# Key and value projections back to back, mixing in the same step, and seven PSUM banks as one pool

### Which function is being tuned?

```python
q = shape(query_states @ wq, T)          # 8 batches, 128 rows, 16 heads of 32
k = shape(key_value_states @ wk, S)      # 2048 context rows
v = shape(key_value_states @ wv, S)
scores = jnp.einsum('bhtd,bhsd->bhts', q, k) + bias
weights = jax.nn.softmax(scores, axis=-1)
attn = jnp.einsum('bhts,bhsd->bhtd', weights, v)
return attn @ wo
```

### Which lines change?

`bank_plan` gives out seven banks to all products of the main walk (turned scores, K, V, the table of the bias, the turned rows, the queries, the spread maxima, the output product, scores, sums), each time the bank that was given out longest ago; `wait_for` waits for the reader of the bank's last product. On TensorE the V projection follows the K projection at once, the scores come after all projections and small products, and `mix` handles the same step as `scores_turned` (none where a batch's first turned scores are made, two in the step after it). The output product stands ahead of the scores. ScalarE copies V within the step, and takes the exponent and the copy of K ahead of the split of the context. VectorE adds the residual in the step of the output product, after the maxima.

```diff
@@ -82,36 +82,66 @@
     return min(t - 1, 2 * (t - FIRST_SCORES))
 
 
-def ring_plan():
-
-    place, user, last, count = {}, {}, {}, 0
+def of_batches(t, first):
+
+    i = t - first
+    return i // (C * G) * G + i % (C * G) if i >= 0 and i % (C * G) < G else None
+
+
+def bank_plan():
+
+    place, user = {}, {}
+    last = {at: ("none", 0) for at in range(POOL_BANKS)}
+    stamp = {at: -1 for at in range(POOL_BANKS)}
     for t in range(STEPS):
-        turn = [("st", HG * (t - LAG) + j) for j in range(HG) if 0 <= t - LAG < LAST_T]
-        turn += [("s", HG * a + j) for a in SCORES_EARLY.get(t, ()) for j in range(HG)]
+        main = t < LAST_T
+        ring = range(POOL_BANKS if main else RING_BANKS)
+        side = ring if main else (RING_BANKS,)
+        turn = [(("st", HG * (t - LAG) + j), ring) for j in range(HG) if 0 <= t - LAG < LAST_T]
+        if main:
+            turn += [(("k", t), ring), (("v", t), ring)]
+        elif t - LAST_T < TAIL_JOBS:
+            turn.append((("job", t - LAST_T), (RING_BANKS + 1,)))
+        if t == 0:
+            turn.append((("table", 0), ring))
         if t in TURN_AT:
-            turn.append(("h", TURN_AT[t]))
-        if FIRST_SCORES <= t <= LAST_T:
-            turn += [("s", HG * main_scores(t) + j) for j in range(HG)]
-        for key in turn:
-            at = count % RING_BANKS
+            turn.append((("h", TURN_AT[t]), ring))
+        i = of_batches(t, SHIFT_STEP)
+        if i is not None and i < B * G:
+            turn.append((("spread", i), side))
+        if t == STD_STEP + 1:
+            turn += [(("x", b), ring) for b in range(B)]
+        if 0 <= t - Q_STEP < B:
+            turn.append((("q", t - Q_STEP), ring))
+        i = t - WO_STEP
+        if i >= 0 and i % (C * G) == 0 and i // (C * G) < B - 1:
+            turn.append((("out", i // (C * G)), side))
+        for a in list(SCORES_EARLY.get(t, ())) + [main_scores(t)] * (FIRST_SCORES <= t <= LAST_T):
+            turn += [(("s", HG * a + j), ring) for j in range(HG)]
+        i = of_batches(t, TOTAL_STEP)
+        if i is not None and i < (B - 1) * G:
+            turn.append((("sum", i), side))
+        for n, (key, banks) in enumerate(turn):
+            at = min(banks, key=lambda x: stamp[x])
             place[key] = at
-            user[key] = last.get(at, ("none", 0))
+            user[key] = last[at]
             last[at] = key
-            count += 1
+            stamp[at] = 64 * t + n
     return place, user
 
 
-RING_PLACE, RING_USER = ring_plan()
-
-
-def ring_st(u, j):
-
-    return RING_PLACE["st", HG * u + j]
-
-
-def ring_s(a, j):
-
-    return RING_PLACE["s", HG * a + j]
+POOL_BANKS = 7
+PLACE, USER = bank_plan()
+
+
+def mixes(t):
+
+    u = t - LAG
+    if t > LAST_T:
+        return [u - 1] if u - 1 < LAST_T else []
+    if u < 0 or u % (C * G) == 0:
+        return []
+    return [u - 1, u] if u % (C * G) == 1 else [u]
 
 
...
@@ -622,10 +654,6 @@
                 high_weights(1)
                 for t in range(STEPS):
                     n, g = divmod(t, G)
-                    if 1 <= t <= LAST_T:
-                        keep_v(t - 1)
-                    if n < B * C - 1:
-                        high_part(n + 1, g)
                     if t == LAST_T:
                         keep_shift((B - 1) * G + G - 2)
                     if 0 <= t - LAG < LAST_T:
@@ -637,6 +665,10 @@
                     if t == LAST_T - 1:
                         item_high(0, 0)
                         item_high(0, 1)
+                    if n < B * C - 1:
+                        high_part(n + 1, g)
+                    if t < LAST_T:
+                        keep_v(t)
                     if t in TURN_AT:
                         high_h(TURN_AT[t])
...
@@ -764,7 +796,8 @@
                     dve.wait_ge(wo_mm, b + 1)
                     dve.wait_ge(x_in, 16 * (b + 1))
                     dst = x_row[:] if b < LAST else x_res[:, b, :]
-                    dve.tensor_tensor(dst, misc[:], x_row[:], ALU.add).then_inc(x_done, 1)
+                    src = home("out", b) if b < LAST else misc
+                    dve.tensor_tensor(dst, src[:], x_row[:], ALU.add).then_inc(x_done, 1)
 
                 def rates():
...
@@ -927,7 +960,7 @@
                         invert(i // (C * G) * G + i % (C * G))
                         if i % (C * G) == G - 1:
                             divide(i // (C * G))
-                    i = t - WO_STEP - 1
+                    i = t - WO_STEP
                     if i >= 0 and i % (C * G) == 0 and i // (C * G) < B - 1:
                         residual(i // (C * G))
...
@@ -1020,14 +1053,40 @@
 
             @block.tensor
             def _(pe):
+                def wait_for(*key):
+
+                    kind, n = USER[key]
+                    if kind == "s":
+                        pe.wait_ge(max_done, n + 1)
+                    elif kind == "st":
+                        pe.wait_ge(shifted, n + 1)
+                    elif kind == "k":
+                        pe.wait_ge(kv_out, 2 * n + 1)
+                    elif kind == "v":
+                        pe.wait_ge(kv_out, 2 * n + 2)
+                    elif kind == "h":
+                        pe.wait_ge(h_lo_done, n + 1)
+                    elif kind == "spread":
+                        pe.wait_ge(shift_out, n + 1)
+                    elif kind == "sum":
+                        pe.wait_ge(rinv_done, n + 1)
+                    elif kind == "out":
+                        pe.wait_ge(x_done, n + 1)
+                    elif kind == "q":
+                        pe.wait_ge(q_done, n + 1)
+                    elif kind == "x":
+                        pe.wait_ge(copied, n + 1)
+                    elif kind == "table":
+                        pe.wait_ge(table_done, 2)
+                    elif kind == "job":
+                        pe.wait_ge(proj_out, n + 1)
+
                 def project(t, values):
 
                     n, g = divmod(t, G)
-                    dst = o_bank if values and t < LAG else kv_bank
-                    if t > LAG or (values and t == LAG):
-                        pe.wait_ge(kv_out, 2 * t + values)
-                    elif t:
-                        pe.wait_ge(kv_out, 2 * t - 1 + values)
+                    key = ("v" if values else "k", t)
+                    wait_for(*key)
+                    dst = home(*key)
                     if g == 0 and not values:
                         pe.wait_ge(ctx_hi_done, (n + 1) * DC)
...
@@ -1092,8 +1142,8 @@
                     m, g = divmod(u, G)
                     b, c = divmod(m, C)
                     pe.wait_ge(exp_done, 2 * (u + 1))
-                    if u == 0:
-                        pe.wait_ge(kv_out, 2 * LAG)
+                    if g == 0:
+                        pe.wait_ge(kv_out, 2 * G * (m + 1))
                     if c == 0 and g == 0 and b:
                         pe.wait_ge(o_done, b)
...
                 def output(b):
 
                     pe.wait_ge(o_done, b + 1)
-                    pe.wait_ge(shift_out, min(b + 2, B) * G)
                     if b == 0:
                         pe.wait_ge(wo_in, 16)
-                    if b == LAST:
-                        pe.wait_ge(x_done, LAST)
+                    if b < LAST:
+                        wait_for("out", b)
+                    dst = home("out", b) if b < LAST else misc
                     for g in range(G):
-                        mm = pe.matmul(misc[:], aT[:, g, :], wo[:, g, :], start=(g == 0), stop=(g == G - 1))
+                        mm = pe.matmul(dst[:], aT[:, g, :], wo[:, g, :], start=(g == 0), stop=(g == G - 1))
                     mm.then_inc(wo_mm, 1)
...
@@ -1289,41 +1327,42 @@
                 for t in range(STEPS):
                     if 0 <= t - LAG < LAST_T:
                         scores_turned(t - LAG)
-                    for a in SCORES_EARLY.get(t, ()):
-                        scores(a)
                     if t < LAST_T:
                         project(t, 0)
+                        project(t, 1)
                     elif 0 < t - LAST_T < TAIL_JOBS:
                         job(t - LAST_T)
+                    if t == 0:
+                        pe.wait_ge(table_in, 32)
+                        pe.matmul(home("table", 0)[0:H, 0:BL], relb[:], onehot, start=True, stop=True).then_inc(table_mm, 1)
                     if t in TURN_AT:
                         turn_h(TURN_AT[t])
-                    i = t - SHIFT_STEP
-                    if i >= 0 and i % (C * G) < G and i // (C * G) < B:
-                        spread(i // (C * G) * G + i % (C * G))
+                    i = of_batches(t, SHIFT_STEP)
+                    if i is not None and i < B * G:
+                        spread(i)
                     if t == STD_STEP + 1:
                         turn_x()
                     if 0 <= t - Q_STEP < B:
                         query(t - Q_STEP)
+                    i = t - WO_STEP
```

(87 more changed lines are left out.)

### What did one profiled run look like?

The page is one execution under the profiler, slowest core; times in us unless marked ns, Lnnn a source line. Parts: engine busy times, 40 slices in busy tenths (PEclk is TensorE's granted clock), DMA queues, the critical chain, the costliest instruction groups (busy, mean ns, idle before and its releaser), DMA issues. The chain is left out here.

```text
span 1919.8 us, 41094 instructions
## 1 busy us (share of the span) xinstructions
PE 1872.0 (98%) x17256; PEld 1433.0 (75%) x17256; DVE 1112.4 (58%) x2121; ACT 811.8 (42%) x1350; POOL 892.5 (46%) x698
## 2 busy tenths in 40 slices
PE   7999999999999999999999999999979999899998
PEld 6777777677677677677677777687757787899997
DVE  4536556656656656656655666756565353555555
ACT  3134444344334344344344344464435241356664
POOL 2116667668678677677667665723420000100003
PEclk9999999999999999999999999999989999899999
DMA  6122122121121212211212221121041202899994
GB/s 216 56 88 78 29 81 62 48 83 55 57 69 60 61 51 67 72 51 57 77 37 81 73 59 47 50 95 46 23 137 45 93 1 92 312 409 364 362 361 147
DMA packets 110265, 204.17 MB, mean 106 GB/s; under 512 B 9824, under 2 KB 47504, under 8 KB 104976
## 3 DMA queue, kind: packets, MB, share of 16 engines
q1 hardware_dynamic: 108816, 197.53, 30.4%
q0 software_dynamic: 1280, 4.20, 0.6%
HBM read 187.52 MB, written 14.18 MB: 105 GB/s over the span
## 5 line engine op out<-in xcount | busy, mean ns | idle before, releaser
L430 POOL TENSOR_TENSOR arena<-arena,probT 128x512 f32<-128x512 f32 x400 | 512.6, 1281 | 234.7 <-ACT probT L518 209.9
L742 DVE TENSOR_REDUCE negm<-bank 128x1 f32<-128x512 f32 x512 | 327.0, 685 | 178.4 <-PE bank L1072 174.0
L723 DVE TENSOR_TENSOR probT<-bank,arena 128x512 f32<-128x512 f32 (+1 forms) x512 | 291.4, 616 | 213.6 <-PE bank L1084 213.5
L518 ACT ACTIVATE probT<-probT 128x1024 f32<-128x1024 f32 x256 | 271.1, 1059 | 239.9 <-DVE probT L723 227.1
L512 ACT ACTIVATE arena<-bank 128x512 f32<-128x512 f32 x128 | 76.4, 597 | 466.0 <-PE bank L1045 466.0
L406 POOL TENSOR_TENSOR h_lo<-ctx_raw,h_hi 128x512 fp32r<-128x512 f32 x124 | 160.7, 1296 | 173.3 <-ACT h_hi L495 168.6
L1102 PEld LDWEIGHTS bank<-probT,arena 128*32 128x32 f32 x4096 | 105.0, 109 | 85.6 <-ACT probT L518 83.4
L1045 PE MATMUL bank<-h_hi,w_hi 128*128 128x512 f32 x512 | 152.7, 420 | 11.3 <-ACT h_hi L495 11.3
L1084 PEld LDWEIGHTS bank<-q,k 32*128 32x128 f32 x4096 | 125.9, 186 | 49.0 <-issue 48.7
L1084 PE MATMUL bank<-q,k 32*128 32x128 f32 x4096 | 150.2, 283 | 2.6 <-DVE negm L742 2.6
L1045 PE MATMUL bank<-w_hi,h_hi 128*128 128x512 f32 x512 | 152.3, 419 | 0.0
(11 more groups left out here) (276 smaller groups left out, 2877.1 us busy)
## 6 DMA issues: line engine op xcount, KB each, us to landing
arena<-w SPq DMA_DIRECT2D x10, 4096.0 KB, 14.7
w_sb<-w SPq DMA_DIRECT2D x40, 1024.0 KB, 7.8
x_res<-bias_table SPq DMA_DIRECT2D x64, 512.0 KB, 5.1
ctx_raw<-ctxT SPq DMA_DIRECT2D x124, 256.0 KB, 3.1
slots<-arena SPq DMA_DIRECT2D x17, 256.0 KB, 3.0
arena<-down SPq DMA_DIRECT2D x11, 256.0 KB, 2.6
b_sb<-b SPq DMA_DIRECT2D x10, 256.0 KB, 6.4
arena<-slots SPq DMA_DIRECT2D x10, 256.0 KB, 5.7
```

What stands on the lines that cost most here:

```text
L430: pool.tensor_tensor(total[:, g], total[:, g], part, ALU.add).then_inc(add_step, 1)
L518: act.activation(pT[:, u % 2, j:j + 2], pT[:, u % 2, j:j + 2], ACT.Exp).then_inc(exp_done, 1)
L723: dve.tensor_tensor(pT[:, u % 2, j, i0:], sc[:, i0:], shift[:, g, j].unsqueeze(1).broadcast_to([P, ST - i0, T]), ALU.add).then_inc(shifted, 1)
L742: dve.tensor_reduce(negm[:, c, h:h + 1], sc[:], AX.X, ALU.max, negate=True).then_inc(max_done, 1)
```

### What were the times without the change?

| | us |
|---|---|
| median of three | 1922.7 |
| the profiled execution | 1922.29 |
| its span | 1919.8 |
| TensorE matmul busy | 1872.0 |
| TensorE weight load busy (overlaps) | 1433.0 |
| VectorE busy | 1112.4 |
| ScalarE busy | 811.8 |
| GpSimd busy | 892.5 |

### What was expected?

TensorE was taken to bound the main walk; -24 us saved, +20 of small waits and +24 for the residual gave about +20 us, so 1942 us, range 1926 to 1955.

### Did it help?

Slower: a run takes 2.6% more time than it did.

The changed kernel took 1971.77 us (median of four, 1970.63 to 1973.83), beside 1922.47 us for the kernel before: 1.0259 times as long, 95% interval 1.0246 to 1.0271. The forecast was 1942 us, with a range up to 1955.

What follows compares the result with a forecast made beforehand.

Steps and rivals of the forecast that it cites:

- The saving: Main walk, K and V projections back to back: 0.2 us a step, about 23 us over 112 steps, 24 with double mixing.
- The wait for the residual: Step after the output product: third turned-score bank waits for VectorE's residual addition, 4 us, in six batches 24 us.
- The waits for maxima: Fourth turned-score bank waits for the previous step's first maximum: 0.3 us in two steps of 16; small waits together near 20.
- steps with sums: Main-walk steps that include sums: TensorE waits some 0.2 us each.
- steps without mixing: Steps with no mixing between scores and next turned scores: the wait for the first maximum is about 1 us.
- the four steps with turned rows of h: Steps where the four turned rows of h are made: TensorE waits about 1 us each.
- only two things count: TensorE time saved, and waits: Main walk: TensorE, busy throughout from 200 to 1000 us, is the bound, so only its saved time and added waits matter.
- The sum: Whole kernel: -24 us saved, +20 of small waits, +24 waiting for the residual addition, about +20 us.

### Why the prediction missed

**The main cause.** The changed kernel is slower because TensorE stood still in six steps for 4.2 us each, waiting for the residual addition that VectorE did behind four biased maxima, and because its clock fell to half in each of these waits. With the residual put ahead of the maxima and nothing else changed the kernel took 1937.5 instead of 1971.8 us: 34 of the 49 us by the medians, 37.5 by the start of the same product near the end of the walk in the two traces. The waits themselves were 25.3 us, the clock behind them about 14, and six waits of 0.31 us on maxima came in their place.

**The saving: right in a plain step, 3 us too large in sum.** The prediction gave K and V back to back 0.2 us a step, some 24 us. The plain step went from 9.07 to 8.85 us, and with the V projection moved back to the end of the step it was 9.07. Other steps saved less: 16 steps took 151.27 us before (from the turned scores at 303.02 to those at 454.29) and, with the residual ahead of the maxima, 150.91 us with 2.69 us of waits (305.54 to 456.45). That is 3.0 us for 16 steps, an estimate of 21 us for the 112.

**The wait for the residual: right, in place and size.** Foreseen were 4 us in six steps, 24 us, from one rule: seven banks in strict turn make the turned scores wait for the output product's bank, whose reader comes fifth in VectorE's queue. Measured were six waits of 4.2 us, 25.3 in all.

**The waits for maxima: right but somewhat small.** The prediction had 0.3 us behind biased maxima, 0.2 in steps with sums, 1 us in steps without mixing; the rows are 0.31, 0.22 and 1.10 (0.85 in the first batch). For the four steps with turned rows of h it had 1 us each; the waits were 2.77, 1.43, 0.99 and 1.07, as VectorE's part of h stands ahead of the maxima and waits for ScalarE: ahead of the first of them ScalarE did the exponent and the copies of K and V, busy from 1217.44 to 1220.67 us, before it split the rows of h. Together 25.3 us against 2.6 before: 23 us where 20 were expected. With V moved back between the scores and the next turned scores they vanished but for the old one of 2.0 us, which the kernel before had too.

**The step that failed: "only two things count: TensorE time saved, and waits".** A third counted, TensorE's speed behind a wait. The sum priced a wait at its length; a wait of 4.2 us cost 6.4 to 7.0. In the third of them the granted clock was 0.50 from 666 us, when the turned scores began, to 671, and their 1.17 us became 2.09. When each wait was filled with 16 otherwise useless products, the turned scores started nearly as late after the scores as before (6.16 us instead of 6.37) but at full clock, and the kernel took 1956.8 us, 15.0 us less; some 14 us of it, by the same product's start in the two traces, are the clock's. With these 14 us in the sum, the forecast of 1942 would have been 1956 us. The section "HAM oscillation" of "TensorE: Matmul & The Clock Gate" in the Trainium skill says that a kernel which waits again and again pays for the fall of the clock at each wait; the six slow stretches here agree (turned scores of 2.09 us each time).

**What the sum left out besides.** At the end of the walk, small things that are not in it: waits of 2.08 us for VectorE's split of the weights, 1.92 for GpSimd's and 0.78 for ScalarE's copy of the spread maxima, against 0.97 and 0.83 at two places there before; slow stretches, again at half clock, that cost about 1.6 us each behind the 2.77, the 2.08 and a gap of 1.70 us; two early waits of 0.4. That is the other part of the miss, some 10 us, and a reason why the kernel with the waits filled was still above the forecast. The gap of 1.70 us stands in the middle of 32 equal products with no releaser named. It is in the changed kernel and in two of its three variants (1.58 us), not in the kernel before and not in the one with 16 more products per batch; its cause stays open and nothing was tried on it.

The account, by spans (1919.8 to 1970.5 us): saving -21, waits for the residual +25.3, the clock behind them +14, maxima +22.7, the end of the walk and the early waits +10 (waits 3.0 net, gap 1.7, slow stretches 4.7, early waits 0.8). That is 51 us where 50.7 were measured. The forecast's sum was -24 + 20 + 24.

### What carries over to other kernels?

A pool given out in strict turn ties each product to the reader of the one N places back: list that reader for every place in the step, with its place in its own engine's queue, and put a late reader ahead of work that waits for something newer. Bringing a producer closer to the next claim on its bank turns slack into waits; here some 21 us saved stood against 23 us of small waits. Price a TensorE wait of several us at its length plus the slow stretch behind it, and look in the clock column for whether there is one.

### What did the runs show of the hardware?

- Behind each of the six waits of 4.2 us the clock was at half for about 5 us of work, 2.1 to 2.7 us lost. The half rate lasted while the engine was already busy again. Waits of 0.2 to 1.4 us in the walk were not followed by slow rows, with one exception: with the V projection at the end of the step, a wait of 0.56 us behind scores that had been stretched from 1.14 to 2.44 us was followed by a group of 2.08 us instead of 1.19.
- The wait of 2.77 us was followed by slow rows in each kernel that had it, but not equally: turned scores of 1.56 us in the changed kernel, 2.09 with the waits filled, and 1.22 with the residual ahead of the maxima, where the projection group behind took 2.08.
- Around 2 us it went both ways. In the changed kernel a wait of 2.05 us for a maximum was followed by turned scores of 1.17 us; in the run with the filled waits the same wait, 2.06 us, with a wait of 1.92 some 7 us earlier, was followed by 1.73 us, and the projections behind the 1.92 began with 2.07. With the V projection at the end of the step, 2.05 us were followed by 1.17, but the next group took 2.02 us. In the kernel before the same 2.05 us cost nothing behind it (clock 1.00 from 1224 to 1230 us).
- Passing from fp32r projections of 128 rows to fp32 products in 32-row tiles and back costs about 0.1 us each way: a group takes 1.00 us as the last, 1.03 as the first and 0.91 inside, whether K or V follows.
